# Final stage of a vision-tower kernel: eight load buffers, one transfer queue, sums in place

### Which function is being tuned?

```python
h = _L0_tok_ref(x, ...)
h = h + _L0_attn_ref(_layernorm(h, axis=-1), ...)
h = h + _L0_ffn_ref(_layernorm(h, axis=-1), ...)
...
# in _L0_ffn_ref, K = 2
top_g, top_i = jax.lax.top_k(probs, K)
gates = jnp.zeros((T, E), dtype=x.dtype).at[jnp.arange(T)[:, None], top_i].set(top_g)
def step(y, params):
    W1e, W2e, ge = params
    h = jax.nn.gelu(xf @ W1e, approximate=False)
    return (y + ge[:, None] * (h @ W2e), None)
```

### Which lines change?

All eight rounds get a buffer of their own, and SyncE issues all loads at the start. Each load and each store is split in two transfers, of 96 and of 8 partitions. The stores move from ScalarE's queue to SyncE's, behind the loads in its program. The sums are written over `hid` and stored from there. GpSimd's part grows from 4 to 5 tiles of a round; its two multiplies go to ScalarE as scaled copies, one for each tile and expert row, and its two adds stay. The loops are written out. `xt` and `weights` are freed before the stage begins.

```diff
def combine_phase(nc, hid, gates, yd, out):

     ctx = ExitStack()
     with ctx:
         sb, sem = sb_of(nc, ctx, "c"), sem_of(nc, ctx, "c")
-        N = TPG
-        yin = [sb(f"yin{u}", [TT, N, K * D]) for u in range(2)]
-        res = [sb(f"res{u}", [TT, N, D]) for u in range(2)]
-        s_in = [sem("in0"), sem("in1")]
+        N = 13
+        ROUNDS = NTILES // N
+        SPLIT = (slice(0, 96), slice(96, TT))
+        WAY = 16 * len(SPLIT)
+        POOLED = 5
+        NV = N - POOLED
+        POOL_STEPS = 2
+        yin = [sb(f"yin{r}", [TT, N, K * D]) for r in range(ROUNDS)]
+        s_in = [sem(f"in{r}") for r in range(ROUNDS)]
         s_one = sem("one")
         s_two = sem("two")
+        s_mul = sem("mul")
         s_pool = sem("pool")
-        POOLED = 4
-        NV = N - POOLED
-        POOL_STEPS = 4
-        s_out = [sem("out0"), sem("out1")]
+        s_out = sem("out")
         yv = yd.rearrange("(t p k) d -> p t (k d)", p=TT, k=K)
         ov = out.rearrange("b n d -> (b n) d").rearrange("(t p) d -> p t d", p=TT)
         block = ctx.enter_context(nc.Block())
-        ROUNDS = NTILES // N

         @block.sync
         def _(sp):
-            def load(r, i, u):
-                wait_count(sp, s_two, NV, r - 2, NV)
-                wait_count(sp, s_pool, POOL_STEPS, r - 2, POOL_STEPS)
-                sp.dma_start(yin[u][:, :, :], yv[:, ds(r * N, N), :]).then_inc(s_in[u], 16)
...
+            for r in range(ROUNDS):
+                for rows in SPLIT:
+                    sp.dma_start(yin[r][rows, :, :], yv[rows, r * N:(r + 1) * N, :]).then_inc(s_in[r], 16)
+            for r in range(ROUNDS):
+                sp.wait_ge(s_two, NV * (r + 1))
+                sp.wait_ge(s_pool, POOL_STEPS * (r + 1))
+                for rows in SPLIT:
+                    sp.dma_start(ov[rows, r * N:(r + 1) * N, :], hid[rows, r * N:(r + 1) * N, :]).then_inc(s_out, 16)
+            sp.wait_ge(s_out, WAY * ROUNDS)

         @block.vector
         def _(dve):
-            def body(r, i, u):
-                dve.wait_ge(s_in[u], i * 16 + 16)
-
-                if isinstance(r, int):
...
+            for r in range(ROUNDS):
+                dve.wait_ge(s_in[r], WAY)
                 for k, s in ((0, s_one), (1, s_two)):
                     for t in range(NV):
-                        row = hid[:, ds(r * N + t, 1), :] if k == 0 else res[u][:, t:t + 1, :]
+                        row = hid[:, r * N + t, :]
                         if k:
-                            wait_count(dve, s_one, NV, r, t + 1)
+                            dve.wait_ge(s_one, NV * r + t + 1)
                         dve.scalar_tensor_tensor(
-                            out=res[u][:, t, :], in0=yin[u][:, t, k * D:(k + 1) * D],
-                            scalar=gates[:, ds(r * N + t, 1), k], in1=row.rearrange("p o d -> p (o d)"),
+                            out=row, in0=yin[r][:, t, k * D:(k + 1) * D], scalar=gates[:, r * N + t, k:k + 1], in1=row,
                             op0=ALU.mult, op1=ALU.add).then_inc(s, 1)

-            rounds(dve, ROUNDS, 2, 0, body)
+        @block.scalar
+        def _(act):
+            for r in range(ROUNDS):
+                act.wait_ge(s_in[r], WAY)
+                for t in range(NV, N):
+                    for k in range(K):
+                        part = yin[r][:, t, k * D:(k + 1) * D]
+                        ins = act.activation(part, part, ACT.Copy, scale=gates[:, r * N + t, k:k + 1])
+                ins.then_inc(s_mul, 1)

         @block.gpsimd
         def _(pool):
-            def body(r, i, u):
-                pool.wait_ge(s_in[u], i * 16 + 16)
-                if isinstance(r, int):
-                    if i > 0:
...
+            for r in range(ROUNDS):
+                pool.wait_ge(s_mul, r + 1)
+                first = yin[r][:, NV:, 0:D]
+                rows = hid[:, r * N + NV:(r + 1) * N, :]
+                pool.tensor_tensor(first, first, yin[r][:, NV:, D:], ALU.add).then_inc(s_pool, 1)
+                pool.wait_ge(s_pool, POOL_STEPS * r + 1)
+                pool.tensor_tensor(rows, rows, first, ALU.add).then_inc(s_pool, 1)

 def vit_tower_kernel(nc, x, gamma, beta, tok_w, tok_b, edge_masks, ident_in, proj_w, k_bias, head_mask, lam, gn,
...
         ident = (sb("ident", [128, 128]), ident_in)
         gates = sb("gates", [TT, NTILES, K])
         table = sb("table", [1, 2, MTILES], I32)
-        xt = sb("xt", [128, TOKENS])
-        token_phase(nc, x, gamma, beta, tok_w, tok_b, edge_masks, ident, hid, xt)
-        attention_phase(nc, proj_w, k_bias, head_mask, lam, ident, xt)
-        weights = sb("weights", [128, E, 2 * F])
...
+        mid = ExitStack()
+        with mid:
+            xt = sb_of(nc, mid, "k")("xt", [128, TOKENS])
+            token_phase(nc, x, gamma, beta, tok_w, tok_b, edge_masks, ident, hid, xt)
+            attention_phase(nc, proj_w, k_bias, head_mask, lam, ident, xt)
+            weights = sb_of(nc, mid, "k")("weights", [128, E, 2 * F])
+            routing_phase(nc, gn, group_mean, out_w, out_b, gate_w, (iota_e, region, dest, tile_no), prefix,
+                          w12, ident, hid, xt, gates, table, weights, xd)
+            expert_phase(nc, weights, ident, table, xd, yd)
         combine_phase(nc, hid, gates, yd, out)
```

More of the change, by code:

```diff
@@ L1597, in combine_phase @@
         block = ctx.enter_context(nc.Block())
-        ROUNDS = NTILES // N
         @block.sync
         def _(sp):
-            def load(r, i, u):
-                wait_count(sp, s_two, NV, r - 2, NV)
-                wait_count(sp, s_pool, POOL_STEPS, r - 2, POOL_STEPS)
-                sp.dma_start(yin[u][:, :, :], yv[:, ds(r * N, N), :]).then_inc(s_in[u], 16)
-            rounds(sp, ROUNDS, 2, 0, load)
+            for r in range(ROUNDS):
+                for rows in SPLIT:
+                    sp.dma_start(yin[r][rows, :, :], yv[rows, r * N:(r + 1) * N, :]).then_inc(s_in[r], 16)
@@ L1609, in _ @@
+            for r in range(ROUNDS):
[4 more added lines that the diff above has]
+            sp.wait_ge(s_out, WAY * ROUNDS)
         @block.vector
         def _(dve):
-            def body(r, i, u):
-                dve.wait_ge(s_in[u], i * 16 + 16)
-                if isinstance(r, int):
-                    if i > 0:
-                        dve.wait_ge(s_out[u], 16 * i)
-                else:
-                    dve.wait_ge(s_out[u], i * 16)
+            for r in range(ROUNDS):
+                dve.wait_ge(s_in[r], WAY)
@@ L1675, in vit_tower_kernel @@
         table = sb("table", [1, 2, MTILES], I32)
-        xt = sb("xt", [128, TOKENS])
-        token_phase(nc, x, gamma, beta, tok_w, tok_b, edge_masks, ident, hid, xt)
-        attention_phase(nc, proj_w, k_bias, head_mask, lam, ident, xt)
-        weights = sb("weights", [128, E, 2 * F])
-        routing_phase(nc, gn, group_mean, out_w, out_b, gate_w, (iota_e, region, dest, tile_no), prefix,
-                      w12, ident, hid, xt, gates, table, weights, xd)
-        expert_phase(nc, weights, ident, table, xd, yd)
+        mid = ExitStack()
[7 more added lines that the diff above has]
+            expert_phase(nc, weights, ident, table, xd, yd)
         combine_phase(nc, hid, gates, yd, out)
```

### Where does the old version spend its time?

How to read it: one execution, slowest core, us unless ns; L and a number is a source line. 1 busy time by engine, 2 the same in 40 slices (tenths; PEclk the granted TensorE clock), 3 DMA queues, 4 the chain that set the end, 5 groups by cost and what they waited for, 6 DMA issues and landing times. The chain is left out here.

```text
span 1866.8 us, 46387 instructions
## 1 busy us (share of the span) xinstructions
PE 1386.2 (74%) x11735; PEld 1247.9 (67%) x11735; DVE 1337.2 (72%) x4496; ACT 1161.1 (62%) x4619; POOL 1100.4 (59%) x1466
## 2 busy tenths in 40 slices
PE   4876759999999999999999995433334049999600
PEld 3776748998999989898989894433233048888500
DVE  4998937888888888888888886766665513333177
ACT  3566547999999999999999994222111036766400
POOL 2454345656565656565656561487787747777534
PEclk8998968999999999999999998555555569999855
DMA  4101000000000000000000002011111223333276
GB/s 147 60 31 31 1 8 2 1 0 0 0 0 0 0 0 0 0 0 0 0 0 0 0 0 97 18 35 36 37 35 37 61 55 101 102 94 100 69 180 163
DMA packets 70146, 70.10 MB, mean 38 GB/s; under 512 B 12597, under 2 KB 60810, under 8 KB 69952
## 3 DMA queue, kind: packets, MB, share of 16 engines
q1 hardware_dynamic: 46616, 41.57, 8.3%
q0 software_dynamic: 12544, 22.29, 4.0%
q10 hardware_dynamic: 10920, 5.54, 1.2%
HBM read 40.43 MB, written 29.88 MB: 38 GB/s over the span
## 5 line engine op out<-in xcount | busy, mean ns | idle before, releaser
L860 ACT ACTIVATE a_prob<-a_bs,a_nmax 128x169 f32<-128x169 f32 x1408 | 549.1, 436 | 54.6 <-DVE a_nmax L916 54.6
L730 PE MATMUL a_bs<-a_kf,a_qm 128*128 128x169 f32 x2816 | 467.6, 314 | 0.3 <-ACT a_prob L860 0.3
L730 PEld LDWEIGHTS a_bs<-a_kf,a_qm 128*128 128x128 f32 x2816 | 409.0, 190 | 30.4 <-issue 26.9
L949 DVE SCALAR_TENSOR_TENSOR a_att<-a_prob,a_rcp 128x169 f32<-128x169 f32 x704 | 357.6, 560 | 65.1 <-POOL a_prob L674 42.5
L860 ACT ACTIVATION_READ_ACCUMULATOR a_prob<-a_bs,a_nmax 128x1 f32 x1408 | 341.5, 243 | 0.0
L916 DVE TENSOR_REDUCE a_nmax<-a_bs 128x3 f32<-128x507 f32 (+1 forms) x512 | 319.5, 624 | 13.2 <-PE a_bs L730 13.2
L674 POOL TENSOR_SCALAR a_prob<-a_prob,a_rcp 128x169 f32<-128x169 f32 x192 | 76.7, 408 | 347.5 <-DVE a_rcp L929 347.5
L1138 POOL DMA_INDIRECT routed_rows<-r_rows,r_slot x208 | 221.8, 1066 | 72.7 <-issue 71.2
L650 POOL TENSOR_TENSOR a_qm<-a_qf,a_hmask 128x1024 f32<-128x1024 f32 x128 | 253.2, 1978 | 2.5 <-ACT a_qf L834 2.5
L1553 DVE COPY e_wc<-k_weights 128x512 f32 x184 | 80.6, 438 | 197.7 <-PE e_yp L1503 117.4
L1570 POOL DMA_INDIRECT expert_rows<-e_ys,e_xin x184 | 180.6, 981 | 67.6 <-issue 37.4
(11 more groups left out here) (189 smaller groups left out, 2698.1 us busy)
## 6 DMA issues: line engine op xcount, KB each, us to landing
e_xin<-routed_rows SPq DMA_DIRECT2D x184, 64.5 KB, 1.8
c_yin<-expert_rows SPq DMA_DIRECT2D x8, 1352.0 KB
t_raw_p<-in_x_dram SPq DMA_DIRECT2D x16, 338.0 KB
out_dram<-c_res ACTq DMA_DIRECT2D x8, 676.0 KB
t_raw_d<-in_x_dram SPq DMA_DIRECT2D x16, 312.0 KB
k_weights<-in_w_dram SPq DMA_DIRECT2D x1, 4096.0 KB, 12.0
routed_rows<-r_rows,r_slot POOLq DMA_INDIRECT x208, 2.4
expert_rows<-e_ys,e_xin POOLq DMA_INDIRECT x184, 2.2
```

The source lines that it names most:

```text
L730: ins = pe.matmul(bs[n % 4][:, s * NT:(s + 1) * NT], qm[u][:, a, t, :], kf[u][:, a, k0:k0 + NT], start=True, stop=True)
L860: ins = act.activation(prob[:, j, a, s, :], bs[n % 4][:, s * NT:(s + 1) * NT], ACT.Exp, bias=nmax[:, a, t:t + 1], accum_out=rsum[:, a, t:t ...
L949: ins = dve.scalar_tensor_tensor(out=att[:, t // 2, at:at + NT], in0=scaled, scalar=factor, in1=plain, op0=ALU.mult, op1=ALU.add)
```

### How fast was the old version?

| | |
|---|---|
| median of 3 runs | 1869.47 us |
| profiled execution, its time | 1868.82 us |
| profiled execution, its span | 1866.8 us |
| first load of the final stage starts | 1768.0 us into the span |
| one load of a round, `c_yin<-expert_rows` | 1352.0 KB, 8 of them, on SyncE's queue |
| one store of a round, `out_dram<-c_res` | 676.0 KB, 8 of them, on ScalarE's queue |
| waits in the final stage for loads: GpSimd, VectorE | 35.5 us, 31.6 us |
| waits in the final stage for stores: GpSimd, VectorE | 22.3 us, 8.3 us |
| ScalarE, one activation of 128x128 in the expert stage (L1524) | 276 ns |

### What was predicted before the run?

The final stage was taken as bound by transfers and its two-buffer loop; loads of 59 to 64 us, stores of 23 to 29 and 3 more gave 85 to 96 against 98.8 us, hence 1859 us, range 1844 to 1869.

### What happened to the run time?

New time over old: 0.9904, so faster.

| | before | after |
|---|---|---|
| median time | 1869.32 us (the three runs above and one more) | 1852.44 us (4 runs, 1848.63 to 1854.53) |
| ratio | | 0.9904, 95% interval 0.9891 to 0.9917 |
| span of the profiled execution | 1866.8 us | 1846.8 us |
| final stage, start of the first load to the end of the span | 98.76 us | 80.82 us (from 1765.98) |

The kernel is 0.96% faster. So experiments are read by the length of this stage as well as by their time. A stage's length comes from one profiled execution (for the changed kernel the fastest of its four runs, 1848.63 us), and the runs of one kernel mostly spread by 1.5 to 9 us, so a difference of two or three us between stages shows nothing by itself.

What follows compares the result with a forecast made beforehand.

Steps and rivals of the forecast that it cites:

- sum for the stage: Final stage: loads 59 to 64 us, stores 23 to 29, start and finish 3; 85 to 96 against 98.8 us.
- side case: Final stage: if stores mix with loads, 16.6 MB at 261 GB/s takes 64 us; stage about 78, time 1849 us.
- The change removes all buffer waits: Final stage: loads no longer wait for a buffer, nor VectorE for a store, waits that starved the DMA engines.
- transfers then set the end: Final stage: sums need 56 us in all, less than the loads, so transfers decide when the stage ends.
- The term that failed: End of the final stage: 5.5 MB of stores at 189 to 242 GB/s take 23 to 29 us.
- A full DMA share: Final stage's transfer rates: shares 0.92 for loads and 0.78 for stores scaled to full, giving up to 189 and 242 GB/s.
- Stores only behind the loads: Final stage: stores share the load queue and were expected to go out only behind all eight loads.
- The sums: Final stage: VectorE keeps 128 of 144 operations at 0.34 us undisturbed; estimated 7 us a round.
- the chain of ScalarE and GpSimd: Final stage: ScalarE's and GpSimd's work, with two GpSimd adds of 1.66 us each, takes 6 us a round.
- The way to be slower: Final stage: stores alone keep 133 GB/s, 42 us behind 64 of loads; stage 109, time 1879 us; slower 0.12.

### Why was the prediction right?

**The main cause.** The kernel before was held by two waits in a loop: a load waited for the sums that free its buffer, and the sums waited for the store that frees theirs. A later round took about 10.4 us, and the DMA share fell to 0.48 and 0.65 over stretches of 5 and 6 us, against 0.91 in between. Most of the gain comes from breaking both waits. On the kernel before, eight load buffers alone measured 1871.74 us (stage 98.9 us, as before 98.8), sums in place alone 1869.98 (96.2), and both together 1860.90 (88.2): 10.6 of the 17.9 us that the change takes off the stage. What remains came with the other parts, which overlap and don't add up. Taking the split back cost 4.5 us of stage (1857.16 us); giving the multiplies back to GpSimd left the time nearly the same (1853.46). No run keeps the two result buffers beside the split, the one queue and ScalarE's multiplies, so what those would gain without sums in place isn't shown.

**Time and direction: right.** 1859 us was forecast, in 1844 to 1869, and 1852.44 was measured. The forecast's own sum for the stage gave 1855 to 1866 us, with a gain of 10 us likeliest; the measured gain of 17 lies outside that sum and inside the range, which reached below a side case of 1849, so the hit owes something to the width of the range.

**"The change removes all buffer waits", and transfers then set the end: right, but not taken apart.** The DMA share is 1.12 while loads run alone (1780 to 1811 us), 0.78 where the last loads and the first stores meet (1817 to 1826), and 0.93 to 0.95 from there to 1844, so in none of these stretches do the engines idle. The prediction did not say which wait mattered, and my own first reading after the result, the eight buffers, was wrong: with two load buffers, and stores going out between the loads, the changed kernel still took 1851.36 us. In it, VectorE's 16 operations last 4.3 us and the whole sums of a round about 7.3, so a buffer comes free before the load in flight has landed. With two buffers and GpSimd's longer sums it took 1863.81 us, with a stage of 88.2 us, still 8.0 less than sums in place alone. So sums in place need a helper: more buffers, shorter sums, or, in part, what the split and the one queue give together.

**The sum for the stage, 85 to 96 us, was mis-sized: it measured 80.8.** Loads took 60.1 us, within the 59 to 64 forecast. The term that failed is the stores behind them, 23 to 29 us and 3 more to start and finish, which measured 20.7 in all. First, stores alone ran at 253 GB/s, above the 189 to 242 taken from the last store of the kernel before; unsplit stores, several behind one another, ran at 238. Second, SyncE gave out the first store at 1817.2, 9 us before the last load landed. After 1826 the stretches add up to 9 x 248 + 9 x 253 + 2.8 x 115, or 4.8 MB, so about 0.7 of the 5.5 MB were already out.

**A full DMA share was assumed, without naming what would give it.** The prediction scaled 0.92 and 0.78 up to 1. The split did that for loads: unsplit, a long queue of loads stays at a share of 0.91 and 182 GB/s; split it shows 1.12 and 199, a share 1.23 times and a rate 1.09 times as high. For stores it gave less: 238 GB/s at 0.85 unsplit, 253 at 0.95 split. The Trainium skill, in "DMA: Bandwidth & Descriptors", section "Why a DMA increments its semaphore by 16 and not by 1", says that a transfer runs on the largest number of engines up to 16 that divides the outer sizes of both its sides. By that rule it is 13 engines for 104 partitions and 16 for 96, and I estimate a share 16/13, or 1.23, times as high. The ratio in the traces agrees; the levels, 0.91 and 1.12 rather than 13/16 and 1, no run here explains.

**Stores only behind the loads: right, and it costs.** The sums of the first round were done at 1783.4, and their store was given out at 1817.2, when SyncE had issued the last load. With the stores on ScalarE's queue the kernel took 1845.45 us and the stage 74.2. The prediction's side case, stores mixed with loads for a stage of 78 us and 1849 us, was that kernel, and was near.

**The sums: mis-sized, off the path.** 7 us a round were forecast for VectorE; it took 4.3 in most rounds. Its 16 operations of 0.346 us (median) overlap, and GpSimd's adds begin only after ScalarE's 3.0 us of multiplies and then run beside little of VectorE's work. In the last round it took 9.0, beside the adds of two rounds. For the chain of ScalarE and GpSimd 6 us were forecast, with two adds of 1.66; it took 7.3, as the first add lasted 2.57 in most rounds.

**The way to be slower did not come:** stores alone would have had to run at 133 GB/s, and ran at 253.

### What carries over to other kernels?

When a stage loops through load, sums and store with two buffers on each side, look for both waits before adding buffers: here, more load buffers alone only moved the wait to the stores, and removing the store's wait alone moved it to the loads. Work in place where the input is dead afterwards, and then give the loads either more buffers or shorter sums to wait for. Keep stores off the queue that holds a long run of loads, and read the DMA share in a stretch that should be full: here it stood at 0.91 until transfers of 104 partitions were split in 96 and 8, and at 1.12 after.

### What was not expected of the hardware?

- **Stores beside loads are nearly free.** With the stores on a queue of their own, loads and stores moved 283 to 304 GB/s together over four stretches of 8 us, where loads alone had moved 191. A round's load still landed every 7.3 us (four rounds from 1793.88 to 1823.07), against 7.6 with no store beside it (three rounds from 1791.59 to 1814.25 in the changed kernel).
- **VectorE and GpSimd hold each other up for long.** A VectorE operation of 0.34 us took up to 1.69 beside GpSimd's adds of 1.53, and up to 1.42 beside its adds of 1.26. A GpSimd multiply of 1.07 us once took 19.8 beside an unbroken run of some seventy VectorE operations. The Trainium skill, in "SBUF — State Buffer", section "Terms", says that the two share a pair of ports that one holds for a whole instruction while the other is fully blocked. The first two numbers agree: each is a little longer than the GpSimd add beside it. The 19.8 us span many instructions, and no run here shows why they came to be so long.
- **The issuing engine is held by its own loads.** SyncE needed 51.15 us to give out 16 loads that nothing held back, almost as long as they took to land.
- **The stage's start moves by up to 7.5 us between profiles** though no instruction ahead of it was edited. No run here shows why.
